# The first stage of an eight-sublayer kernel joined to its first wide attention, and both wide prologues reordered by head group

## The diff under test

The first stage no longer has a block of its own: `Start` holds its pieces, and `wide_attention` places them among its own instructions when `first` is set. The context is read in four parts of eight tiles, in rows of the token order, behind the first quarter of `x`; the other three quarters of `x`, the output weights and the bias follow on the same queue. The key, query and value weights are issued by ScalarE. The context is transposed by 32 transposes of 128 x 96 instead of 64 of 64 x 96, two banks at a time at eight places of the prologue. The statistics of `x` are taken for tiles 0 to 7 first; those of the other tiles, with a second square root, come after the shift of tile 1. The peaks of the context move into the loop's first eight tiles.

In both wide attentions the prologue makes group 0's keys and queries, then the scores of tile 0 and its values, and only then group 1's keys, the scores of tile 1 and group 1's queries. ScalarE instead of VectorE copies the values of tile 0.

```diff
@@ -258,7 +258,7 @@
 
 def queries_and_keys_done(g):
 
-    return (12, 16)[g] if g < 2 else quarter_done(2 * g - 3, 3)
+    return (8, 16)[g] if g < 2 else quarter_done(2 * g - 3, 3)
...
@@ -824,7 +824,7 @@
-def wide_attention(k, tag, load_next, out=None):
+def wide_attention(k, tag, load_next, out=None, first=False):
...
+        st = Start(k, ctx, a, (wq, wk, wv, wo, bias)) if first else None
...
         @block.sync
         def _(sp):
+            if st is not None:
+                st.sync(sp)
             load_next(sp)
             if rt is None:
@@ -949,32 +952,66 @@
                                      stop=c == PAIRS - 1)
                 last.then_inc(a.projected, 1)
 
-            pe.wait_ge(k.load_even, loaded)
-            for n in range(8):
+            if st is None:
+                pe.wait_ge(k.load_even, loaded)
+            else:
+                st.turn_tensor(pe, 0)
+                st.turn_tensor(pe, 1)
+                pe.wait_ge(st.wk_in, 16)
+                pe.wait_ge(st.ctxT_ready, 1)
+            for n in range(4):
                 after(pe, a.qk_ready, n - 1)
-                keys(n // 4, n % 4, n % 2)
+                keys(0, n, n % 2)
             turn_xn(0)
+            if st is not None:
+                pe.wait_ge(st.wq_in, 16)
+            pe.wait_ge(a.xnT_ready, 1)
+            for n in range(4, 8):
+                pe.wait_ge(a.qk_ready, n - 1)
+                queries(0, n % 4, n % 2)
+            if st is not None:
+                st.turn_tensor(pe, 2)
+                st.turn_tensor(pe, 3)
+            scores(0)
+            if st is not None:
+                pe.wait_ge(st.wv_in, 16)
+            for b in range(2):
+                pe.wait_ge(a.qk_ready, 7 + b)
+                values(0, b)
+            for n in range(8, 12):
+                if n < 10:
+                    pe.wait_ge((a.v0_ready, a.v1_ready)[n % 2], 1)
+                else:
+                    pe.wait_ge(a.qk_ready, n - 1)
+                keys(1, n % 4, n % 2)
+            if st is not None:
+                st.turn_tensor(pe, 4)
+                st.turn_tensor(pe, 5)
+            scores(1)
             turn_xn(1)
-            for n in range(8):
-                pe.wait_ge(a.qk_ready, n + 7)
-                if n % 4 == 0:
-                    pe.wait_ge(a.xnT_ready, n // 4 + 1)
-                queries(n // 4, n % 4, n % 2)
-            scores(0)
-            for b in range(2):
-                pe.wait_ge(a.qk_ready, 15 + b)
-                values(0, b)
-            scores(1)
+            pe.wait_ge(a.xnT_ready, 2)
+            for n in range(12, 16):
+                pe.wait_ge(a.qk_ready, n - 1)
+                queries(1, n % 4, n % 2)
+            if st is not None:
+                st.turn_tensor(pe, 6)
+                st.turn_tensor(pe, 7)
             turn_xn(2)
 
             for t in range(TILES):
                 more = t < QK_SLOTS
                 turn(t)
+                if t == 0:
+                    pe.wait_ge(a.qk_ready, 16)
+                    if st is not None:
+                        pe.wait_ge(st.ctxT_ready, CTX_BANKS)
                 if more:
                     pe.wait_ge(a.v0_ready, t + 1)
                     quarter(t, 0, 0)
                     pe.wait_ge(a.v1_ready, t + 1)
                     quarter(t, 1, 1)
+                if t == 1 and st is not None:
+                    pe.wait_ge(st.wo_in, 64)
                 if t:
                     project(t - 1)
                 if more:
...
-            norm_root_scalar(act, k, a.norm)
-            for n in range(8):
-                copy_quarter(a.keys[n // 4], n % 4, n % 2, n + 1)
-            copy_xnT(0)
-            copy_xnT(1)
-            for n in range(8):
-                copy_quarter(a.q[n // 4], n % 4, n % 2, n + 9)
-            exp(0)
-            copy_xnT(2)
-
...
+            if st is None:
+                norm_root_scalar(act, k, a.norm)
+            else:
+                st.scalar(act)
+                st.copy_scalar(act, 0)
+                st.copy_scalar(act, 1)
+                st.root_scalar(act, 0)
+            for n in range(4):
+                copy_quarter(a.keys[0], n % 4, n % 2, n + 1)
+            copy_xnT(0)
+            for n in range(4, 8):
+                copy_quarter(a.q[0], n % 4, n % 2, n + 1)
+            if st is not None:
+                st.copy_scalar(act, 2)
+                st.copy_scalar(act, 3)
+            copy_values(0, 0)
+            copy_values(0, 1)
+            copy_quarter(a.keys[1], 0, 0, 9)
+            copy_quarter(a.keys[1], 1, 1, 10)
+            exp(0)
+            copy_quarter(a.keys[1], 2, 0, 11)
+            copy_quarter(a.keys[1], 3, 1, 12)
+            if st is not None:
+                st.copy_scalar(act, 4)
+                st.copy_scalar(act, 5)
+            copy_xnT(1)
+            for n in range(12, 16):
+                copy_quarter(a.q[1], n % 4, n % 2, n + 1)
+            if st is not None:
+                st.copy_scalar(act, 6)
+                st.copy_scalar(act, 7)
+            copy_xnT(2)
 
...
+                if t == 0 and st is not None:
+                    st.root_scalar(act, 1)
...
-            norm_stats_vector(dve, k, a.norm)
+            if st is None:
+                norm_stats_vector(dve, k, a.norm)
+            else:
+                st.first_vector(dve)
+                st.factors_vector(dve, 0)
             for m in range(3):
                 normalise_group(m)
             top(0)
             shift(0)
-            copy_values(0, 0)
-            copy_values(0, 1)
+            total(0)
             top(1)
             shift(1)
-            total(0)
+            if st is not None:
+                st.rest_vector(dve)
 
...
             for t in range(TILES):
+                if t == 1 and st is not None:
+                    st.factors_vector(dve, 1)
...
+                if t < CTX_BANKS and st is not None:
+                    st.peak_vector(dve, t)
...
-            pool.wait_ge(k.load_even, loaded)
+            if st is None:
+                pool.wait_ge(k.load_even, loaded)
+            else:
+                st.gpsimd(pool)
             divide(0)
...
-def start(k, load_next):
...
+PARTS = 4
+PART = TILES // PARTS
+CTX_BANKS = 8
+
+
+class Start:
+
+
+    def __init__(self, k, ctx, attention, weights):
+            return Signals.new(k.nc, name)
+
+        self.k, self.a, self.weights = k, attention, weights
+        self.rows = k.spare[:, 0:TILES * C].rearrange("p (t c) -> p t c", c=C)
...
+    def sync(self, sp):
+        k, d = self.k, self.k.dram
+        _, _, _, wo, bo = self.weights
+        xv = d["x"].rearrange("b s d -> (b s) d").rearrange("(t p) d -> p t d", p=P)
+        cv = d["ctx_768"].rearrange("b s c -> (b s) c").rearrange("(t p) c -> p t c", p=P)
+
+        def part(i):
+            return slice(i * PART, (i + 1) * PART)
+
+        sp.dma_start(k.x[:, part(0), :], xv[:, part(0), :]).then_inc(self.x_in[0], 16)
+        for i in range(PARTS):
+            sp.dma_start(self.rows[:, part(i), :], cv[:, part(i), :]).then_inc(self.ctx_in[i], 16)
+        for i in range(1, PARTS):
+            sp.dma_start(k.x[:, part(i), :], xv[:, part(i), :]).then_inc(self.x_in[i], 16)
+        by_head = d["L0_xattn_Wo"].rearrange("(i r f) n -> r f i n", r=4, f=DH)
+        for head, half, at in ((0, 0, 0), (2, 1, 0), (3, 0, 4), (1, 1, 4)):
+            sp.dma_start(wo[half * DH:(half + 1) * DH, at:at + 4, :], by_head[head]).then_inc(self.wo_in, 16)
+        with k.nc.allow_non_contiguous_dma(reason="a bias, the same on every partition"):
+            sp.dma_start(bo, d["L0_xattn_bo"].partition_broadcast(P)).then_inc(self.bias_in, 16)
+
+    def scalar(self, act):
+        d = self.k.dram
+        wq, wk, wv, _, _ = self.weights
+        act.dma_start(wk, d["L0_xattn_Wk"]).then_inc(self.wk_in, 16)
+        act.dma_start(wq, d["L0_xattn_Wq"]).then_inc(self.wq_in, 16)
+        act.dma_start(wv, d["L0_xattn_Wv"]).then_inc(self.wv_in, 16)
+
+    def gpsimd(self, pool):
+        k = self.k
+        pool.memset(k.ident[:, :], 0.0).then_inc(self.zeros_at, 1)
+        pool.wait_ge(self.zeros_at, 1)
+        pool.affine_select(out=k.ident[:, :], in_=k.ident[:, :], compare_op=ALU.not_equal, fill=1.0,
+                           base=0, pattern=[[-1, P]], channel_multiplier=1).then_inc(self.consts, 1)
+        pool.memset(k.eps[:, :], LN_EPS).then_inc(self.ones_at, 1)
+        pool.memset(k.ones[:, :], 1.0).then_inc(self.ones_at, 1)
+        pool.wait_ge(self.consts, 1)
...
+        pool.memset(k.ctxT[C:C + 1, :], 1.0).then_inc(self.ones_at, 1)
+        pool.wait_ge(self.ones_at, 3)
+
+    def turn_tensor(self, pe, n):
+        if n == 0:
+            pe.wait_ge(self.consts, 1)
+        if n % 2 == 0:
+            pe.wait_ge(self.ctx_in[n // 2], 16)
+        after(pe, self.ctxT_ready, n - 1)
+        for j in range(4):
+            last = pe.transpose(self.a.A[0:C, n % 2, j * P:(j + 1) * P], self.rows[:, 4 * n + j, :],
```

(109 more changed lines are left out.)

## What the kernel has to compute

```python
def _L3_xattn_ref(x, context, Wq, Wk, Wv, Wo, bo):      # layer 0 has the same form
    q = (x @ Wq).reshape(B, Nq, 16, 64).transpose(0, 2, 1, 3)
    k = (context @ Wk).reshape(B, Nk, 16, 64).transpose(0, 2, 1, 3)
    v = (context @ Wv).reshape(B, Nk, 16, 64).transpose(0, 2, 1, 3)
    sim = jnp.einsum('bhid,bhjd->bhij', q, k) * 64 ** (-0.5)
    out = jnp.einsum('bhij,bhjd->bhid', jax.nn.softmax(sim, axis=-1), v)
    return out.transpose(0, 2, 1, 3).reshape(B, Nq, 1024) @ Wo + bo

x = x + _L0_xattn_ref(_layernorm(x, axis=-1), ctx_768, ...)
x = x + _L0_ffn_ref(_layernorm(x, axis=-1), ...)
...
x = x + _L3_xattn_ref(_layernorm(x, axis=-1), ctx_768, ...)
x = x + _L3_ffn_ref(_layernorm(x, axis=-1), ...)
```

## Baseline

| | before |
|---|---|
| median of 3 runs | 1737.31 us |
| lowest to highest | 1735.89 to 1740.59 us |
| profiled execution, its own time | 1726.77 us |
| its span in the profile | 1724.9 us |
| PE busy | 1520.6 us (88%) |
| VectorE (DVE) busy | 1143.7 us (66%) |
| ScalarE (ACT) busy | 840.4 us (49%) |
| GpSimd (POOL) busy | 428.9 us (25%) |
| mean granted TensorE clock | 0.941 |

### One profiled run, no edit

The page is one execution under the profiler, slowest core; times in us unless marked ns, Lnnn a source line. Parts: engine busy times, 40 slices in busy tenths (PEclk is TensorE's granted clock), DMA queues, the critical chain, the costliest instruction groups (busy, mean ns, idle before and its releaser), DMA issues. The chain is left out here.

```text
span 1724.9 us, 49063 instructions
## 1 busy us (share of the span) xinstructions
PE 1520.6 (88%) x19649; PEld 1184.4 (69%) x19654; DVE 1143.7 (66%) x2630; ACT 840.4 (49%) x1549; POOL 428.9 (25%) x474
## 2 busy tenths in 40 slices
PE   4799999988858648989988996999979999999877
PEld 3578787774326336857765774888858888887777
DVE  3456666657686784359976996777746676777643
ACT  3344444445455554447743775222244454555544
POOL 1122222220003302044544441000012224233344
PEclk9899999998978867989999998999989999999999
DMA  9970000000000000010001000000020000000354
GB/s 219 271 158 3 2 2 2 2 2 25 1 14 1 1 8 0 1 42 3 3 6 45 3 3 2 1 0 0 1 62 2 2 3 15 2 15 15 94 152 120
DMA packets 83315, 56.26 MB, mean 33 GB/s; under 512 B 16305, under 2 KB 76052, under 8 KB 83108
## 3 DMA queue, kind: packets, MB, share of 16 engines
q1 hardware_dynamic: 80836, 49.05, 12.1%
q0 software_dynamic: 2272, 4.27, 0.7%
HBM read 31.20 MB, written 22.56 MB: 31 GB/s over the span
## 5 line engine op out<-in xcount | busy, mean ns | idle before, releaser
L870 PE MATMUL bank<-ctxT,even 96*128 96x256 f32 x512 | 126.0, 393 | 12.2 <-PEq L49 12.2
L1185 POOL TENSOR_TENSOR l0x_prob<-l0x_prob,l0x_share 128x1024 f32<-128x1024 f32 x32 | 60.9, 1904 | 298.6 <-DVE l0x_share L1111 298.6
L1468 PE MATMUL bank<-l2f_xnT,odd 128*128 (+1 forms) x512 | 132.8, 382 | 0.6 <-DVEq L3133 0.6
L887 PE MATMUL bank<-even,ctxT 96*64 96x512 f32 x512 | 124.0, 605 | 0.3 <-ACT l3x_q L1018 0.3
L1185 POOL TENSOR_TENSOR l3x_prob<-l3x_prob,l3x_share 128x1024 f32<-128x1024 f32 x32 | 60.8, 1900 | 249.3 <-DVE l3x_share L1111 249.3
L870 PEld LDWEIGHTS bank<-ctxT,even 96*128 96x128 f32 x512 | 95.9, 198 | 25.3 <-issue 12.5
L1495 ACT ACTIVATE l2f_silu<-bank 128x256 f32<-128x256 f32 x128 | 49.1, 384 | 128.4 <-PE bank L1468 128.4
L1468 PEld LDWEIGHTS bank<-l2f_xnT,odd 128*128 128x128 f32 x512 | 88.3, 193 | 7.6 <-DVEq L3133 0.8
L1483 PEld LDWEIGHTS bank<-odd,l2f_hidden 128*128 128x128 f32 x512 | 75.9, 193 | 19.3 <-DVE l2f_hidden L1514 11.8
L1107 DVE TENSOR_REDUCE l0x_total<-l0x_prob 128x16 f32<-128x1024 f32 x32 | 39.0, 1220 | 72.6 <-ACT l0x_prob L1027 72.6
L1483 PE MATMUL bank<-odd,l2f_hidden 128*128 128x128 f32 x512 | 80.4, 280 | 7.7 <-DVE l2f_hidden L1514 7.2
(11 more groups left out here) (472 smaller groups left out, 3964.4 us busy)
## 6 DMA issues: line engine op xcount, KB each, us to landing
expert_rows<-blank SPq DMA_DIRECT2D x8, 2178.0 KB, 21.4
l3x_q<-in_L_ffn_W SPq DMA_DIRECT2D x39, 256.0 KB, 2.7
odd<-in_L_ffn_w SPq DMA_DIRECT2D x2, 1408.0 KB, 8.9
l3x_keys<-expert_rows SPq DMA_DIRECT2D x39, 66.0 KB, 2.4
odd<-in_L_ffn_W SPq DMA_DIRECT2D x10, 256.0 KB, 4.5
x<-in_x SPq DMA_DIRECT2D x4, 512.0 KB, 8.4
spare<-in_ctx SPq DMA_DIRECT2D x1, 1536.0 KB, 12.7
even<-in_L_xattn_Wq SPq DMA_DIRECT2D x2, 512.0 KB
```

The lines of the kernel that those rows point to most:

```text
L870: last = pe.matmul(ring[bank][:, e * GT:(e + 1) * GT], wk[:, p * P:(p + 1) * P], k.ctxT[0:C, g * GT:(g + 1) * GT], start=True, stop=True)
L887: last = pe.matmul(ring[b][r * SEQ:(r + 1) * SEQ, :], k.ctxT[0:C, at:at + SEQ], w[:, :, r, :], start=True, stop=True)
L1185: pool.tensor_tensor(a.prob[u % 3][:, :, :], a.prob[u % 3][:, :, :], spread(a.share[u % 2][:, :], SEQ), ALU.mult).then_inc(a.prob_ready, 1)
L1468: last = pe.matmul(out, self.up[:, e, c * P:(c + 1) * P], moving, start=True, stop=True)
```

## On the chip

Change in run time: -1.7%.

| | before | after |
|---|---|---|
| median, first comparison | 1737.31 us | 1703.08 us |
| lowest to highest | 1725.87 to 1740.59 us | 1701.69 to 1713.97 us |
| ratio, 95% interval | | 0.9828 (0.98 to 0.9856) |
| profiled execution | 1726.77 us | 1713.97 us |

The ratio stands for 29.9 us (0.0172 x 1737.31); it is formed from the runs and is not the quotient of the two medians, which lie 34.2 us apart. The two profiled executions differ by only 12.8 us; the before one is near the fast end of its runs, the after one is the slowest of its five.

The account below looks back on a forecast made before the run. TensorE was taken to bound the tile loop (busy 88% of the span) but not the prologue where the change acts. 16.5 + 2 + 5 - 2.5 = 21 us less gave 1716 us, range 1707 to 1728.

Parts of the forecast that it names:

- Work can begin at 11 us, with the first quarter of the context: Layer 0 prologue: TensorE can start once the context's first quarter, 384 KB, arrives, estimated at 11 us instead of 13.64.
- the way to the slower side that the forecast named: Weights and x delay context to 25 us, copies stall both prologues 10 us, late statistics delay tiles: about 1744 us; slower 0.02.
- 29.7 us of work and 2 us of new waits, so the first transpose at 42.7 us: Layer 0 prologue: kept work plus waits on ScalarE's copies put tile 0's transpose 16.5 us earlier than 59.24 us.
- The dip behind the idle stretch costs 2 us: Layer 0, query matmuls after the wait for tile 0's probabilities: their slowdown of 2 us should go.
- 2.5 us given back in the first tiles: Layer 0's first tiles: second square root, peaks and late statistics cost 2.5 us against the gain.
- 5 us less in layer 3: Layer 3 wide attention: group 1's keys and queries fill the 5.7 us wait for first probabilities, 5 us less.

## Afterwards

### Why the forecast of 21 us less was right in its parts, and too small

The forecast was 1716 us, in a range of 1707 to 1728. The ratio puts the changed kernel at 1707.4 us (0.9828 x 1737.31), at the fast edge of that range; the median of its own five runs, 1703.08 us, lies 4 us below it. In a second comparison the median was 1708.29 us.

**The main cause.** TensorE bounds both wide attentions, and the change fills the time in which it stood still ahead of their tile loops. In layer 0 the first transpose of probabilities came at 40.1 and 39.3 us in two traces, against 59.2 and 59.4 before; in layer 3 the part up to the last such transpose took 348.8 and 349.3 us against 354.3 and 354.2. Together the two wide attentions took 21.9 and 26.0 us less in two pairs of traces. Of that, 18.7 and 19.2 us are time in which TensorE ran no matmul (37.2 and 37.6 us in layer 0's stage before, 22.2 and 22.1 after; 11.4 and 11.7 us in layer 3's, 7.7 and 7.9 after); the rest is shorter time of the matmuls themselves. The timed runs show 29.9 us (ratio 0.9828, 0.98 to 0.9856) and, once more, 27 us (0.9844, 0.9798 to 0.989).

**Both parts count, and within their intervals they add.** With the new order alone (first stage and barrier as before) the kernel took 0.9915 of the time before (0.9891 to 0.9939), with the joining alone (both prologues in the old order) 0.9905 (0.9879 to 0.9932). The two gains add to 0.0180; both parts together gave 0.0172, and 0.0156 in the second comparison. The traces show why they would add: the joining takes the gap of 9.5 us behind the first stage and 2.5 us of the wait for the context, and leaves the wait of 5.7 us for tile 0's probabilities; the new order takes that wait and leaves the gap.

**"Work can begin at 11 us, with the first quarter of the context": right.** It began at 10.74 us in the first trace, and between 10.7 and 11.1 us in all of the joined kernels. The context came as early as forecast with ScalarE's weight loads beside it: the way to the slower side that the forecast named (context at 25 us, prologues stalled by 10 us) did not occur.

**"29.7 us of work and 2 us of new waits, so the first transpose at 42.7 us": a little long, and the largest error of the sum.** From 10.74 to 40.11 us are 29.4 us, the waits of 0.78, 1.09 and 0.91 us among them, so 26.6 us were work. The 29.7 us had counted a wait of 0.83 us ahead of the second scores as work. And the context's 32 transposes of 128 x 96, spread over the prologue, took 5.0 us (1.92 and three times 1.04) where the 64 smaller ones had taken 7.18; with all 32 in a row, in the run with the joining alone, they took 6.77. So this term was 19.1 us, 20.1 in the second pair of traces, not 16.5.

**"The dip behind the idle stretch costs 2 us": right in the first pair of traces, and 0.45 us in the second.** The 16 query matmuls behind the first transpose took 5.70 us in the first trace of the kernel before, 4.20 us in its second, and 5.20 us with the joining alone; an idle stretch of 5.7 to 5.8 us stood ahead of the transpose in all three. In the five traces with the new order, without that stretch, they took 3.75 us each time. That the term came out at 2 us in the first pair is luck in part: what the stretch costs is not the same each time. Granted clock by stretches of 10 us (columns: busy time of TensorE's matmuls, of its weight loads, of VectorE, ScalarE and GpSimd, then the granted clock, DMA share, GB/s), the kernel before ahead of the changed one:

```profile
20.00:30.00 10.00, 0.82 (x8) 0.60 (x6) 8.32 (x35) 1.16 (x2) 0.00 (x0) 1.00 0.80 194
...
50.00:60.00 10.00, 3.35 (x76) 2.16 (x73) 7.16 (x10) 1.45 (x3) 2.03 (x1) 0.75 1.23 275
60.00:70.00 10.00, 9.97 (x124) 7.21 (x126) 3.03 (x5) 4.20 (x6) 2.18 (x2) 0.74 1.23 275
```

```profile
30.00:40.00 10.00, 8.10 (x105) 6.49 (x103) 7.84 (x26) 7.82 (x14) 1.90 (x1) 1.00 1.19 281
40.00:50.00 10.00, 8.02 (x68) 5.14 (x72) 5.28 (x16) 5.60 (x8) 2.31 (x2) 0.90 1.23 264
50.00:60.00 10.00, 10.00 (x154) 8.34 (x146) 5.71 (x10) 6.34 (x9) 0.43 (x1) 0.93 1.23 273
```

Before, TensorE was idle for 5.82 us and the mean grant fell to 0.75 and 0.74 of 2.4 GHz, so part of the time ran at 1.2 GHz; after, the rows up to 40 us show 1.00. The Trainium skill, "TensorE: Matmul & The Clock Gate" (Part 1: The HAM clock gate), says that "the default state is throttled, and activity releases the throttle". The rows agree with it in part: the grant is low around that idle stretch and 1.00 in the prologue that has none. But it is 1.00 in the kernel before from 20 to 30 us, where TensorE was busy for 0.82 us of 10, and 0.93 in the changed kernel from 50 to 60 us, where it was busy all the time.

**"2.5 us given back in the first tiles": right in size, and the place is known.** The wait of 1.88 us at tile 0 comes from ScalarE's order: a table load of 1.28 us and the square root of 0.31 us stand ahead of two bank copies that TensorE's next values need. With the square root behind these copies the wait was 0.25 us and tile 0's step 8.80 us, the same as with the new order alone, which has no late statistics and no peaks there; as the change has it, the step was 11.96 us in one trace and 10.42 us in the other. So the root costs 1.6 to 3.2 us at tile 0, and the rest of the late work nothing that shows. But moving it brought only 0.5 us at the end of that attention, against the second trace of the change, and no difference that the timed runs can tell.

**"5 us less in layer 3": right**, 5.5 and 4.9 us in the two pairs.

**What the forecast did not see: the split of the statistics carries a good part of the gain.** It had the late statistics only as a loss of 2.5 us. With all statistics in one group ahead of the first normalised tiles, the rest of the change as it is, the ratio was 0.9918 (0.9884 to 0.9951) instead of 0.9828 and 0.9844: 13 to 16 us of the gain by the timed runs, though the interval of the second comparison (up to 0.989) overlaps that of this run. In the trace layer 0's wide attention ended 4 to 9 us later; the rest of the loss was not found there. The reason for what the trace shows is an order again: the square root stands ahead of the key copies in ScalarE's order, so a late `x` stops the keys too, though they need none of it. TensorE waited 9.09 us there.

**What stays open.** The wide stages gain 22 and 26 us in the traces; the two comparisons of timed runs show 27 to 30 (0.0156 x 1735.01 = 27). Part of that distance goes with the granted clock of the single execution. Of 16 timed runs of the kernel before, the five shortest (1727 to 1733 us) had a mean grant of 0.937 to 0.941 and the five longest (1738 to 1742 us) 0.931 to 0.933. Its two traced executions (1726.77 and 1729.53 us, 6 to 11 us below its median) had 0.941 and 0.936, those of the change 0.936 and 0.940, so the first pair sets a fast execution of the one against a slow one of the other. The part of the kernel between the two wide attentions, with the same work everywhere, took 871 to 881 us in eight traces; in the shortest its matmuls were busy for 743.8 us and in the longest for 755.1, so the difference is slower matmuls. Why the grant differs between executions was not tried. In these eight traces the kernels with the new order have 878 to 881 us in that stretch and those with the old one 871 to 876. If that were an effect of the order, the order alone would gain about 8 us and not the 14.8 (10.6 to 18.9) that were timed; the runs don't settle it.

### What to carry to other kernels

In a kernel bound by one engine, look for the places ahead of a loop where that engine stands still, ask what it waits for, and move work there that is ready: here the second group's keys and queries behind the first scores, and a first stage's loads and reductions among the next stage's. Where an in-order engine copies results out for the bound one, whatever stands in its queue ahead of the copies must not wait for late data: behind one square root that did, TensorE waited 9.09 us. And when one profiled execution of each kernel shows less or more than the timed runs, compare the mean grants of the executions and split the traces by stage before explaining the difference: a stretch with the same work lay 4.6 us apart in two traces of one kernel, and 10 us apart over eight traces.

### What the runs showed of the hardware that was not expected

- The same wait of 1.88 us at tile 0 was followed by different clocks in two executions of the changed kernel. In the first the grant fell (0.90 between 40 and 50 us, 0.91 to 0.93 in the rows up to 80 us) and the next 8 value matmuls took 2.46 us; in the second it stayed at 1.00 in all these rows and they took 1.94 us. The second one's row of granted clock:

```profile
40.00:50.00 10.00, 8.12 (x159) 5.67 (x158) 5.58 (x13) 5.75 (x9) 2.31 (x2) 1.00 1.23 274
```

- In each of the eight traces TensorE waits once for 3.3 to 4.0 us in the first 61 us of layer 0's loop, put down to "issue": the profile shows nothing that it waited for. The two shown here are the first traces of the kernel before and of the change. The DMA share was 1.23 and 1.20 in the 5 and 6 us around their beginning, no more than in rows without such a wait. What TensorE waited for is open.

```profile
84.99 0.44 PE L939 MATMUL bank<-l0x_probT,l0x_values 64*64 64x64 f32 x11 [4.03 <-issue]
```

```profile
100.87 0.48 PE L942 MATMUL bank<-l0x_probT,l0x_values 64*64 64x64 f32 x6 [3.85 <-issue]
```

- The rows of the granted clock do not show every slow matmul. With the new order alone the first 16 key matmuls behind the idle 9.55 us took 7.08 us (634 ns each in the median) and the next 16 3.80 us (379 ns); in the change the first 16 took 5.97 us. The rows from 10 to 40 us show a grant of 1.00 in both. Here is the row of the new order alone:

```profile
30.00:40.00 10.00, 9.27 (x28) 7.13 (x29) 3.26 (x14) 4.71 (x9) 0.00 (x0) 1.00 0.95 309
```
